# Casting the third weight matrix from fp32 to fp16 on GpSimd instead of ScalarE

**Profile.** The page is one execution under the profiler, slowest core; times in us unless marked ns, Lnnn a source line. Parts: engine busy times, 40 slices in busy tenths (PEclk is TensorE's granted clock), DMA queues, the critical chain, the costliest instruction groups (busy, mean ns, idle before and its releaser), DMA issues.

```text
span 194.9 us, 2651 instructions; the slowest of 8 cores (190.3 to 194.9 us)
## 1 busy us (share of the span) xinstructions
PE 184.2 (95%) x966; PEld 105.7 (54%) x966; DVE 128.7 (66%) x326; ACT 77.8 (40%) x126; POOL 29.8 (15%) x79
## 2 busy tenths in 40 slices
PE   7699999999999999999999999999999999999940
PEld 7368687655455674454444666644444444444830
DVE  1533889998299766965997455746889733242781
ACT  3108367875998251141465444822122121232200
POOL 3512352006000014610000000003220000000160
PEclk9856999999999999999999999999999999999997
DMA  5799999997000000000000000000100000000011
GB/s 131 194 313 262 252 336 328 318 346 274 5 0 3 0 0 0 2 0 3 0 0 0 0 3 0 0 0 0 57 27 27 2 0 3 0 0 0 0 59 61
DMA packets 4627, 14.65 MB, mean 75 GB/s; under 512 B 769, under 2 KB 2818, under 8 KB 3202
## 3 DMA queue, kind: packets, MB, share of 16 engines
q1 hardware_dynamic: 4610, 14.44, 23.7%
HBM read 13.39 MB, written 1.05 MB: 74 GB/s over the span
## 4 chain that ended last, share of the span: by engine, by line
PE 87%; DVE 5%; DMA 2%; POOL 2%; issue 1%; POOLq 0%; SPq 0%
PE ffn L377 31%; PE ffn L378 31%; PE ffn L405 2%; DMA x_io<-x_dram 2%; PE attn L377 2%; PE attn L393 2%; PE attn L385 2%; PE attn L476 2%; PE attn L477 2%; DVE stats L697 2%; PE down L476 2%; PE down L477 2%; PE down L378 2%; PE down L377 2%; PE attn L378 2%; PE down L393 2%
## 5 line engine op out<-in xcount | busy, mean ns | idle before, releaser
L377 PE MATMUL ffn<-h_op,w_f 128*128 128x512 f16 x224 | 84.9, 379 | 0.0
L378 PE MATMUL ffn<-h_op,w_f 128*128 128x512 f16 x224 | 84.9, 379 | 0.0
L632 ACT ACTIVATE full<-ffn,mix_scale 128x512 f32<-128x512 f32 x28 | 19.3, 688 | 70.6 <-PE ffn L378 70.6
L807 DVE TENSOR_SCALAR h_op<-full 128x512 f16<-128x512 f32 x32 | 13.6, 425 | 35.7 <-ACT full L632 35.5
L378 PEld LDWEIGHTS ffn<-h_op,w_f 128*128 128x128 f16 x224 | 21.9, 98 | 26.1
L377 PEld LDWEIGHTS ffn<-h_op,w_f 128*128 128x128 f16 x224 | 21.9, 98 | 25.9
L714 DVE SCALAR_TENSOR_TENSOR h_op<-full,h_op 128x512 f16<-128x512 f32 (+1 forms) x56 | 34.3, 612 | 1.3
L338 POOL TENSOR_TENSOR var_plus<-mean_var,eps 128x1 f32<-128x1 f32 x32 | 7.4, 231 | 156.9 <-DVE mean_var L699 156.6
L378 PE MATMUL ffn<-x_op,w_f 128*128 128x256 f16 (+1 forms) x96 | 26.4, 308 | 0.0
L377 PE MATMUL ffn<-x_op,w_f 128*128 128x256 f16 (+1 forms) x96 | 26.4, 308 | 0.0
L341 POOL TENSOR_TENSOR rstd<-var_plus,minus_half 128x1 f32<-128x1 f32 x32 | 19.8, 617 | 2.5
(11 more groups left out here) (90 smaller groups left out, 203.2 us busy)
## 6 DMA issues: line engine op xcount, KB each, us to landing
w_f<-w_dram SPq DMA_DIRECT2D x5, 1024.0 KB, 25.1
h_op<-w_dram SPq DMA_DIRECT2D x4, 1024.0 KB, 12.4
w_spare<-w_dram SPq DMA_DIRECT2D x2, 1024.0 KB, 23.4
x_io<-x_dram SPq DMA_DIRECT2D x8, 128.0 KB, 13.8
out_dram<-x_io SPq DMA_DIRECT2D x8, 128.0 KB, 2.0
bw_sb<-bw_dram SPq DMA_DIRECT2D x2, 256.0 KB, 4.9
rows_sb<-rows_dram SPq DMA_DIRECT2D x1, 256.0 KB, 15.9
b_row<-rows_dram SPq DMA_DIRECT2D x1, 1.0 KB
```

What stands on the lines that cost most here:

```text
L377: pe.matmul(bank, w, hi(op)[:, k, cols], start=start, stop=False)
L378: return pe.matmul(bank, w, lo(op)[:, k, cols], start=False, stop=stop)
L632: act.activation(full[n % UNIT_BUFS][:, :], mix_bank(t, n)[:, :], ACT.Gelu, scale=mix_scale[:, layer, c:c + 1]).then_inc(gelu_done, 1)
L807: dve.tensor_scalar(hi(op)[part], full[n % UNIT_BUFS][:, :], 2.0 ** power, None, ALU.mult).then_inc(g_hi, 1)
```

**Timings so far.**

| what | value |
|---|---|
| time, median of 3 runs | 193.83 us (193.69 to 196.37) |
| the profiled execution's own time (span of its slowest core, core 4) | 194.9 us, the fastest core 190.3 us |
| TensorE matmul busy | 184.2 us (95%) |
| VectorE busy | 128.7 us (66%) |
| ScalarE busy | 77.8 us (40%) |
| GpSimd busy | 29.8 us (15%) |
| casts on ScalarE (L578), 22 | 1.04 to 1.07 us each, from 15.2 to 98.1 us |
| casts of H1 among them | two from 23.3 us on, one each at 37.3, 40.1, 42.7 and 45.3 us, two from 49.45 us on |
| granted TensorE clock, core 4 | 0.88 from 15 to 28 us, 1.00 from 28 to 100 us |

**Computes.**

```python
x = L0_attn_x                                    # 16 x 512 x 256, fp32
x = x + layernorm(attn(layernorm(x)))
x = x + layernorm(ffn(layernorm(x)))

def attn(x, A, B, W, b):                         # a linear recurrence over the 512 positions
    u = einsum('bld,nd->bln', x, B)
    h[l] = A * h[l - 1] + u[l]
    return einsum('bln,on->blo', h, W) + b

def ffn(x):                                      # all weights are -1, 0 or 1, given as fp32
    h = silu(tlin(x, w1_w, w1_s)) * tlin(x, w2_w, w2_s)    # 256 -> 1024
    h = gelu(tlin(h, h1_w, h1_s))                # 1024 -> 1024: the third weight matrix
    h = gelu(tlin(h, h2_w, h2_s))                # 1024 -> 1024
    return tlin(h, w3_w, w3_s)                   # 1024 -> 256

def tlin(x, w, s): return einsum('bsi,oi->bso', x, w) * s
```

**Patch.** The eight casts of H1 (casts 4 to 11) leave ScalarE's program. GpSimd makes them as `tensor_copy` of the same 1,024 columns, one after another, behind the reciprocal roots of t0 and ahead of the scaled row and the roots of t1. They count on a semaphore of their own, `h1_cast`, and the waits of TensorE and VectorE for a cast go through `wait_cast`, which picks the semaphore. The other 14 casts stay on ScalarE.

```diff
+    CASTS_H1 = H2 // CC
...
+        h1_cast = sem("h1_cast")
...
+        def wait_cast(eng, n):
+
+            if CASTS_UP < n <= CASTS_H1:
+                eng.wait_ge(h1_cast, n - CASTS_UP)
+            else:
+                eng.wait_ge(w_cast, n if n <= CASTS_UP else n - (CASTS_H1 - CASTS_UP))
...
-        UP_CASTS = {11: (6,), 12: (7,), 13: (8,), 14: (9,), 15: (10, 11)}
...
+            def cast_h1(n):
+                piece, at = divmod(n * CC, WC)
+                pool.wait_ge(w_loaded[piece], 16)
+                pool.tensor_copy(w_f16[:, n * CC:(n + 1) * CC], staged(piece)[:, at:at + CC]).then_inc(h1_cast, 1)
...
                 for kind, j in ((1, 0), (1, 1), (2, 0), (2, 1), (1, 2), (1, 3), (2, 2), (2, 3)):
                     rstd_of(kind, t0, j)
                 if not exact:
+                    for n in range(CASTS_UP, CASTS_H1):
+                        cast_h1(n)
                     pool.wait_ge(rows_loaded, 16)
...
                         if not exact and t.par == 0 and n == KH:
-                            pe.wait_ge(w_cast, CASTS_UP + KH + k + 1)
+                            wait_cast(pe, CASTS_UP + KH + k + 1)
...
                     if not exact:
-                        pe.wait_ge(w_cast, CASTS_UP + k + 1)
+                        wait_cast(pe, CASTS_UP + k + 1)
...
                 if not exact:
-                    pe.wait_ge(w_cast, CASTS)
+                    wait_cast(pe, CASTS)
...
                 turn2_hi(t0, 0)
                 if not exact:
-                    cast_w(CASTS_UP)
-                    cast_w(CASTS_UP + 1)
                     act.wait_ge(consts, 4)
                 for i in range(UP_STEPS[0]):
                     up(t0, i)
                     if i == SECOND_HALF - 1:
                         turn2_hi(t0, 1)
-                    for c in UP_CASTS.get(i, ()):
-                        if not exact:
-                            cast_w(c)
...
-                dve.wait_ge(w_cast, (n + 1) * WC // CC)
+                wait_cast(dve, (n + 1) * WC // CC)
```

**After the run.** Change in run time: +1.8%.

| what | before | after |
|---|---|---|
| time, median | 193.76 us (4 runs) | 197.37 us (4 runs) |
| ratio after to before | | 1.0179, 95% interval 1.0158 to 1.0201 |
| profiled execution: its own time, span of the slowest core | span 194.9 us (core 4) | 197.31 us, span 195.2 us (core 7) |
| spans of the eight cores | 190.3 to 194.9 us | 193.1 to 195.2 us |
| VectorE busy | 128.7 us | 132.0 us |

The kernel is 3.6 us slower, a loss clear of noise.

What follows compares the result with a forecast made beforehand. The prediction took TensorE, busy in fixed order with VectorE close behind, to set the end from 28 us on. Late roots of the second tile would idle it some 3.4 us: 193.8 + 3.4 gives 197.2 us, range 193.5 to 201.3 us.

Steps and rivals of the forecast that it cites:

- TensorE sets the end, and work taken from ScalarE shortens nothing: From 28 us on, TensorE's fixed order sets the end; of the eight moved casts it waited for one, gain about 0.14 us.
- A cast takes 2.5 us on GpSimd: Casts between the roots of the two tiles, from 29.5 us: 2.5 us each, so the eight end at 49.5 us.
- The roots of the second tile come 4.6 us late and TensorE idles 3.4 us behind them: Second tile's roots end at 52.8 us instead of 48.2 us; 1.2 us are absorbed, TensorE stands idle some 3.4 us.
- If GpSimd and VectorE hold each other up, a cast takes 3 us and the time is 201 us: Slower alternative for GpSimd's eight casts: mutual hold-up with VectorE, 3 us per cast, 201 us in all; no chance of its own.

**Why the time came out as forecast, and by another way than forecast.**

**The main cause.** The loss of 3.6 us is VectorE's, slowed by GpSimd's casts in the 9 us in which they run. Six splits of the hidden layer, each with two SBUF operands, took 861 ns instead of 413 ns (6 x 0.45 = 2.7 us), two normalisations 756 instead of 448 ns on the mean (0.6 us, all of it in the second), and one small two-operand instruction 0.38 instead of 0.15 us (0.2 us): 3.5 us together, against 3.61 us measured for the kernel and 3.57 us on one core between TensorE's first product with the up matrices and its first with the third matrix (12.28 us before, 15.85 us after). With eight casts added on GpSimd and nothing taken from ScalarE the kernel took 1.0241 (1.0163 to 1.0318) times its own time before. With no cast of the third matrix anywhere it was at 0.9947 (0.9893 to 1.0002), with splits at 409 ns. With the split reading one operand from PSUM, beside the same casts, the split took 410 ns and the loss on the way to the third matrix shrank to 0.65 us.

**Why VectorE's time was the kernel's time.** In the up steps of the first tile VectorE goes through a gate and a split each step, 0.74 us by the starts in its timeline, and TensorE through eight matmuls in 0.87 us. That leaves VectorE 0.13 us of room a step, and the normalisation and the split of x use it up: from 28 to 38 us, before the change, VectorE was busy for all 10.00 us and TensorE for 9.98 us (core 7). Beside the casts its step is 1.18 us. After the change the chain of waits runs on VectorE alone from 26.7 to 37.4 us, and these are its steps:

```profile
29.02 0.40 DVE full L789
29.41 0.78 DVE h_op L724 x2
30.19 0.40 DVE full L789
30.59 0.78 DVE h_op L724 x2
```

TensorE, whose order is fixed, makes up none of it later: from 38 to 50 us it is busy for all 12.00 us.

**"TensorE sets the end, and work taken from ScalarE shortens nothing": right, but only half of what mattered.** The run without any cast of the third matrix bears it out: its ratio of 0.9947 has an interval that reaches 1.0002, so even leaving out the casts altogether gains nothing that is clear of noise. But from 28 to 37 us VectorE was as full as TensorE, and the prediction read only the stretch from 37 to 50 us, which the casts, ending at 35.6 us, never reached.

**"A cast takes 2.5 us on GpSimd": wrong, by more than a factor of two.** It took 1.03 us where nothing of VectorE's slowed it, as long as on ScalarE, and 1.23 us at most. The price was worked out from a `tensor_scalar` of 256 columns at 0.86 us. A copy with a change of type is another operation, and the row could not price it.

**"The roots of the second tile come 4.6 us late and TensorE idles 3.4 us behind them": wrong.** The eight casts ended at 35.6 us, and after one more small instruction GpSimd sat idle 8.78 us before the first of these roots was asked for. VectorE waited 0.51 us for the last root, the same as before the change. This term of the sum is zero.

**"If GpSimd and VectorE hold each other up, a cast takes 3 us and the time is 201 us": the mechanism was the right one, the victim the wrong one.** It was priced by what it does to the cast, which lost at most 0.2 us. It does most to VectorE, whose splits doubled. The profile before showed the splits of 0.41 us and the source their two operands, so the question was in reach; that a cast doubles them is shown by no row of before.

So 197.2 us, forecast, and 197.37 us, measured, agree by accident: an absent 3.4 us stood in for 3.6 us of another origin.

**How a split and a cast meet.** Core 7 after the change, two casts and the split between them:

```profile
29.86 1.22 POOL L355 CAST w_f<-h_op 128x1024 f16<-128x1024 f32 x1
30.51 0.85 DVE L724 SCALAR_TENSOR_TENSOR h_op<-full,h_op 128x256 f16<-128x256 f32 x1
31.03 1.23 POOL L355 CAST w_f<-w_spare 128x1024 f16<-128x1024 f32 x1
```

The split began while a cast ran and ended 0.33 us after the next GpSimd instruction had begun (31.36 - 31.03); for the six splits beside the casts this was 0.29 to 0.33 us. The next cast took 1.23 us instead of 1.03 us. The rows look as if each waited until the other's instruction was done, so that a split loses what is left of the cast. In the second run with eight casts added, a split that began only 0.08 us after a cast took 1.24 us (core 0), as this reading would have it. It is read from the rows; no run was made to test it.

**What the Trainium skill says beside this.** GPSIMD Engine Reference, section Key points, says that GpSimd shares its SBUF interfaces with VectorE, with contention for VectorE instructions in a two-port mode or with two SBUF inputs. For two SBUF inputs the traces agree beside casts, 413 to 861 ns, but not beside memsets, where the split kept 411 ns; the gate that reads PSUM stayed at 473 ns. The fp32 normalisation, with one tensor input, was stretched too; that it runs in a two-port mode no run here shows. The same page, section Engine selection, calls GpSimd's one-input elementwise work roughly line-rate; 1.03 us for 1,024 columns here, against 1.05 us on ScalarE, agrees.

**What stays open.** That a cast's read holds up the split, and not its conversion, is argued and not shown: the memsets had neither. Not every GpSimd read does it: a `tensor_scalar` of 256 columns ran on GpSimd from 35.57 to 36.59 us, and the split begun at 36.20 us took its plain 0.41 us. Nor was it tried to put the casts where VectorE has room.

**What to carry to other kernels.**

Before moving work to GpSimd, look at what VectorE does in the same microseconds and count its instructions that read two SBUF tensors, or that go fp32 from SBUF to SBUF with one tensor operand. In this kernel each of them took two to three times its time beside a GpSimd cast, so the price of the move fell on VectorE's chain rather than on GpSimd, and a free GpSimd said nothing of it. Where such an operand can be had from PSUM, or the GpSimd work can stand beside VectorE work that reads PSUM, the two ran side by side at nearly full speed (splits of 410 ns beside casts of 1.03 to 1.09 us).

**What the runs showed of the hardware that was not expected.**

- A GpSimd cast of 128x1024 from fp32 to fp16 took 1.03 us, no more than ScalarE's 1.05 us, while a GpSimd `tensor_scalar` of 256 columns took 0.86 us.
- GpSimd memsets of 128x1024 fp16, about 0.91 us apart (10.92 us for twelve), left the two-operand split at 411 ns but stretched the fp32 normalisation beside them to 1.01 us. Casts held up both kinds, the normalisation to 1.10 us.
- A split beside a GpSimd cast took 0.84 to 0.93 us after the change, and 1.24 us where it began 0.08 us after the cast: how long it is held up varies with when it begins.
- VectorE instructions with one operand in PSUM kept their length beside casts to within 1%: 473 ns and 679 ns, against 473 and 681 ns before.
